# A shift mix and its two norms laid into the attentions on either side of it, in halves

**Profile.** How to read it: one execution, slowest core, us unless ns; L and a number is a source line. 1 busy time by engine, 2 the same in 40 slices (tenths; PEclk the granted TensorE clock), 3 DMA queues, 4 the chain that set the end, 5 groups by cost and what they waited for, 6 DMA issues and landing times.

```text
span 1036.6 us, 17704 instructions
## 1 busy us (share of the span) xinstructions
PE 878.6 (85%) x6398; PEld 584.3 (56%) x6398; DVE 674.6 (65%) x2551; ACT 451.1 (44%) x1037; POOL 283.7 (27%) x259
## 2 busy tenths in 40 slices
PE   4999998899999999998999981667922499899998
PEld 3788876566667666675556561223501343576646
DVE  3766756767576666656546359999999754645353
ACT  4655646555565564534144444122331244313360
POOL 0567770387677786830000000000000000000000
PEclk9999999999999999998889986788755598989999
DMA  8730000000000000000000000000000000000000
GB/s 240 158 69 2 1 2 1 1 2 1 2 1 1 1 1 2 1 1 0 1 1 2 1 2 1 1 1 1 1 0 1 2 2 1 1 1 2 1 2 21
DMA packets 25480, 13.65 MB, mean 13 GB/s; under 512 B 13097, under 2 KB 23729, under 8 KB 25394
## 3 DMA queue, kind: packets, MB, share of 16 engines
q1 hardware_dynamic: 25394, 12.52, 4.9%
HBM read 11.99 MB, written 0.52 MB: 12 GB/s over the span
## 4 chain that ended last, share of the span: by engine, by line
DVE 21%; PE 18%; issue 15%; ACT 1%; DVEq 0%; POOLq 0%
DVE w_found L2109 4%; DVE w_R L2052 4%; PE PS L1556 3%; PE PS L93 2%; DVE w_R L2050 2%; DVE w_found L2107 2%; DVE w_gated_keys L2105 2%; PE PS L2570 2%; PE PS L2556 1%; DVE w_left_or_diagonal L2048 1%; DVE w_up_or_diagonal L2043 1%; PE PS L1565 1%; PE PS L2243 1%; PE PS L2257 1%; PE PS L1616 1%
## 5 line engine op out<-in xcount | busy, mean ns | idle before, releaser
L820 POOL TENSOR_SCALAR wide_probs<-wide_probs,wide_inv 128x512 f32<-128x512 f32 x124 | 191.9, 1566 | 103.4 <-DVE wide_inv L708 103.4
L783 ACT ACTIVATE wide_probs<-PS,wide_nmax 128x512 f32<-128x512 f32 x128 | 87.1, 687 | 92.7 <-DVE wide_nmax L698 92.6
L553 POOL TENSOR_SCALAR wide_probs<-wide_probs,wide_inv 128x128 f32<-128x128 f32 (+1 forms) x120 | 89.4, 768 | 58.3 <-DVE wide_inv L447 58.3
L93 PE MATMUL PS<-constants 128*128 128x256 f32 x326 | 90.3, 405 | 6.6 <-DVEq L98 6.6
L698 DVE TENSOR_REDUCE wide_nmax<-PS 128x2 f32<-128x1024 f32 x64 | 75.4, 1219 | 13.0 <-PE PS L599 13.0
L608 PEld LDWEIGHTS PS<-constants,wide_probs 128*128 128x128 f32 x512 | 57.2, 141 | 29.6 <-issue 28.8
L513 ACT ACTIVATE wide_probs<-PS,wide_nmax 128x256 f32<-128x256 f32 (+1 forms) x128 | 52.3, 428 | 45.1 <-DVE wide_nmax L437 45.1
L93 PEld LDWEIGHTS PS<-constants 128*128 128x128 f32 x326 | 59.2, 199 | 22.6 <-DVEq L98 9.0
L1887 PE MATMUL PS<-w_up_or_diagonal,constants 128*128 128x512 f32 (+2 forms) x44 | 29.7, 766 | 47.4 <-DVE w_up_or_diagonal L2043 47.4
L608 PE MATMUL PS<-constants,wide_probs 128*128 128x128 f32 x512 | 68.2, 276 | 1.1 <-DVE wide_pT L702 1.1
L702 DVE COPY wide_pT<-PS 128x512 f32<-128x512 f32 x64 | 44.2, 691 | 30.7 <-PE PS L608 28.2
(11 more groups left out here) (443 smaller groups left out, 1985.6 us busy)
## 6 DMA issues: line engine op xcount, KB each, us to landing
ctx_by_lane<-ctx_dram SPq DMA_DIRECT2D x4, 256.0 KB, 7.0
top_w<-L_ffn_W_dram SPq DMA_DIRECT2D x2, 512.0 KB
constants<-constants_dram SPq DMA_DIRECT2D x1, 679.0 KB, 5.4
x<-x_dram SPq DMA_DIRECT2D x1, 512.0 KB, 4.2
l0x_wq<-L_xattn_Wq_dram SPq DMA_DIRECT2D x1, 512.0 KB, 9.1
l0x_wk<-L_xattn_Wk_dram SPq DMA_DIRECT2D x1, 512.0 KB, 5.6
l0x_wv<-L_xattn_Wv_dram SPq DMA_DIRECT2D x1, 512.0 KB, 6.7
l0x_bv<-L_xattn_bv_dram SPq DMA_DIRECT2D x1, 512.0 KB, 5.2
```

The source lines that it names most:

```text
L93: pe.matmul(self.PS[:, bank, 0:2 * P].rearrange("p (a d) -> p a d", a=2), self.ident, self.ident.unsqueeze(1).to_broadcast((P, 2, P)), sta ...
L553: scaled = pool.tensor_scalar(probs, probs, self.inverse(n)[:, qt, h:h + 1], None, ALU.mult)
L783: act.activation(self.probs(n, qt, h), PS[:, self.S[qt][h], :], ACT.Exp, bias=w.nmax[:, (2 * n + qt) % 4, h:h + 1], accum_out=w.sums[:, n ...
L820: scaled = pool.tensor_scalar(probs, probs, self.inverse(n, qt)[:, h:h + 1], None, ALU.mult)
```

**Starting point.**

| | us |
|---|---|
| median of 3 runs | 1032.7 (1028.84 to 1035.1) |
| time of the profiled execution | 1038.41 |
| its span, first to last instruction | 1036.6 |
| TensorE busy | 878.6 (85% of the span) |
| VectorE busy | 674.6 (65%) |
| ScalarE busy | 451.1 (44%) |
| GpSimd busy | 283.7 (27%) |
| mean granted TensorE clock | 0.906 of 2.4 GHz |

**Reference program.**

```python
x = x + causal_attention(layernorm(x), ctx)   # 16 heads of 64, keys and values from ctx
x = x + shift_mix(layernorm(x))
x = x + cross_attention(layernorm(x), ctx)    # 16 heads of 64, all 512 rows of ctx

def shift_mix(x):
    x_prev = concatenate([zeros((B, 1, C)), x[:, :-1, :]], axis=1)
    xr = mu_r * x + (1.0 - mu_r) * x_prev
    xk = mu_k * x + (1.0 - mu_k) * x_prev
    r = sigmoid(einsum('btc,dc->btd', xr, W_r))
    k_act = square(relu(einsum('btc,dc->btd', xk, W_k)))
    return r * einsum('btc,dc->btd', k_act, W_v)
```

**Patch.** Class `ShiftMix` becomes `MixFlow`. Its work, with the norm ahead of it and the norm behind it, is cut into two halves of two sequences each (f = 0 and 1) and into steps, and the steps are called from the lists of the two attentions. Half 0 stands in the causal attention: statistics at the end of period 8, `y` in 9, turning and shares in 10, shifts and product k in 11, square in 12, product r in 13, output product, gate and second statistics in 14, second `y` and turning at the end. Half 1 stands in the cross attention: statistics before its first period, `y` in 0, then 1, 2, 3, 4 for the products, 5 and 6 for the second norm, 7 for the second turning. The products of the mix use bank QV, at the end of a period's scores and before its `values`, so TensorE waits there until VectorE has taken the v out of it. The root of the norms goes from ScalarE to GpSimd (an addition and a power, `pool_root`), Sigmoid becomes a Tanh of half the argument with 1 added and a factor 0.5 in the addition, the mix's weights are turned at the start of the causal attention, and the squares of the context go one by one into the cross attention's periods 8 to 23. Two of the eight meetings, both norms between the attentions and their `keep_busy` products go. The five weight transfers keep their place in SyncE's list.

```diff
-    SHARED = (1, 2, 3, 6, 7)
+    SHARED = (1, 4, 5)
...
+class MixFlow:
...
+    def tensor_weights(self, pe, bank):
+        pe.wait_ge(self.loaded, 80)
+        for i in range(3):
+            mm = pe.transpose(bank[:, i * P:i * P + P], self.w_in[:, i, :], self.k.ident)
+        mm.then_inc(self.by_p, 1)
...
+    def tensor_turn(self, pe, f, bank, again=False):
+        self.wait_v(pe, "y_again" if again else "y", f)
+        for i, t in enumerate(self.tiles(f)):
+            mm = pe.transpose(bank[:, i * P:i * P + P], self.k.y[:, t, :], self.k.ident)
+        mm.then_inc(self.by_p, 1)
...
+    def tensor_k(self, pe, f, bank):
+        self.wait_v(pe, "weights", 0)
+        self.wait_v(pe, "shift_k", f)
+        self.wait_a(pe, "yT", f)
+        pe.matmul(bank, self.wT[:, 1, :], self.xk[:, 2 * f:2 * f + 2, :].rearrange("p b l -> p (b l)"), start=True, stop=True).then_inc(self.by_p, 1)
...
+    def tensor_r(self, pe, f, bank):
+        self.wait_v(pe, "shift_r", f)
+        self.wait_a(pe, "relu", f)
+        for i, t in enumerate(self.tiles(f)):
+            mm = pe.matmul(bank[:, i * P:i * P + P], self.xr[:, t // 2, (t % 2) * P:(t % 2) * P + P], self.wT[:, 0, :], start=True, stop=True)
+        mm.then_inc(self.by_p, 1)
+    def tensor_out(self, pe, f, bank):
+        self.wait_v(pe, "square", f)
+        self.wait_a(pe, "tanh", f)
+        for i, t in enumerate(self.tiles(f)):
+            mm = pe.matmul(bank[:, i * P:i * P + P], self.ka[:, t * P:t * P + P], self.wT[:, 2, :], start=True, stop=True)
+        mm.then_inc(self.by_p, 1)
...
+    def scalar_yT(self, act, f, bank, again=False):
+        self.wait_p(act, "turned_again" if again else "turned", f)
+        act.copy(self.k.yT[:, self.cols(f)], bank).then_inc(self.by_a, 1)
+    def scalar_relu(self, act, f, bank):
+        self.wait_p(act, "k", f)
+        act.activation(self.kr[:, self.cols(f)], bank, ACT.Relu).then_inc(self.by_a, 1)
+    def scalar_tanh(self, act, f, bank):
+        self.wait_p(act, "r", f)
+        act.activation(self.r[:, 4 * f:4 * f + 4, :], bank.rearrange("p (t d) -> p t d", t=4), ACT.Tanh, scale=0.5).then_inc(self.by_a, 1)
...
+    def vector_stats(self, v, f, again=False):
+        ln, x, more = self.k.ln, self.k.x, "_again" if again else ""
+        if again:
+            self.wait_v(v, "x", f)
+        for t in self.tiles(f):
+            done = v.bn_stats(ln.stats[:, t, :], x[:, t, :])
+        done.then_inc(self.by_v, 1)
+        self.wait_v(v, "stats" + more, f)
+        for t in self.tiles(f):
+            done = v.bn_aggr(ln.mv[:, t, :], ln.stats[:, t, :])
+        done.then_inc(self.by_v, 1)
+    def pool_root(self, pool, f, again=False):
+        ln, tiles = self.k.ln, slice(4 * f, 4 * f + 4)
+        self.wait_v(pool, "mean_var_again" if again else "mean_var", f)
+        pool.tensor_scalar(ln.rstd[:, tiles], ln.mv[:, tiles, 1], EPS, None, ALU.add).then_inc(self.by_g, 1)
+        self.wait_g(pool, "var_again" if again else "var", f)
+        pool.tensor_tensor(ln.rstd[:, tiles], ln.rstd[:, tiles], ln.half[:, tiles], ALU.pow).then_inc(self.by_g, 1)
+    def vector_y(self, v, f, again=False):
+        ln, k = self.k.ln, self.k
+        self.wait_g(v, "root_again" if again else "root", f)
+        for t in self.tiles(f):
+            done = v.tensor_scalar(k.y[:, t, :], k.x[:, t, :], ln.mv[:, t, 0:1], ln.rstd[:, t:t + 1], ALU.subtract, ALU.mult)
+        done.then_inc(self.by_v, 1)
...
+    def vector_shares(self, v, f):
+        self.wait_a(v, "yT", f)
+        self.wait_v(v, "mixes", 0)
+        for i, dst in ((1, self.xk), (0, self.xr)):
+            v.tensor_scalar(dst[:, 2 * f:2 * f + 2, :], self.half_yT(f), self.mu[:, i:i + 1], None, ALU.mult).then_inc(self.by_v, 1)
+    def vector_shifts(self, v, f):
+        yT = self.half_yT(f)
+        for i, dst, share in ((1, self.xk, "share_k"), (0, self.xr, "share_r")):
+            mixed = dst[:, 2 * f:2 * f + 2, 1:L]
+            self.wait_v(v, share, f)
+            v.scalar_tensor_tensor(mixed, yT[:, :, 0:L - 1], self.omu[:, i:i + 1], mixed, ALU.mult, ALU.add).then_inc(self.by_v, 1)
+    def vector_square(self, v, f):
+        self.wait_a(v, "relu", f)
+        v.tensor_tensor(self.ka[:, self.cols(f)], self.kr[:, self.cols(f)], self.kr[:, self.cols(f)], ALU.mult).then_inc(self.by_v, 1)
...
+    def vector_add(self, v, f, bank):
+        x, tiles = self.k.x, slice(4 * f, 4 * f + 4)
+        self.wait_p(v, "out", f)
+        self.wait_a(v, "tanh", f)
+        v.scalar_tensor_tensor(self.t[:, tiles, :], self.r[:, tiles, :], 1.0, bank.rearrange("p (t d) -> p t d", t=4), ALU.add, ALU.mult).then_inc(self.by_v, 1)
+        self.wait_v(v, "gated", f)
+        v.scalar_tensor_tensor(x[:, tiles, :], self.t[:, tiles, :], 0.5, x[:, tiles, :], ALU.mult, ALU.add).then_inc(self.by_v, 1)
...
+    TURN, K, R, OUT, AGAIN = 10, 11, 13, 14, 15
...
+            if m == self.TURN + 4:
+                mix.wait_a(pe, "yT", 0)
+            if m == self.K + 4:
+                mix.wait_a(pe, "relu", 0)
...
+            if m == self.R + 2:
+                mix.wait_a(pe, "tanh", 0)
...
+            if self.TURN <= m < self.AGAIN and m != 12:
+                pe.wait_ge(w.v_sb, 2 * m + 4)
+            if m == self.TURN:
+                mix.tensor_turn(pe, 0, spare)
+            elif m == self.K:
+                mix.tensor_k(pe, 0, spare)
+            elif m == self.R:
+                mix.tensor_r(pe, 0, spare)
+            elif m == self.OUT:
+                mix.tensor_out(pe, 0, spare)
             values(m)
+        mix.wait_v(pe, "gated", 0)
+        mix.tensor_turn(pe, 0, spare, again=True)
...
-            if b:
-                k.ln.vector_stats(v, self.norm_next, k.x, range(QT * b - QT, QT * b), QT * b - QT)
...
+        mix.vector_weights(v, PS[:, self.T[0], :])
...
+            if m == self.K:
+                mix.vector_shifts(v, 0)
...
+            if m == 8:
+                mix.vector_stats(v, 0)
+            elif m == 9:
+                mix.vector_y(v, 0)
+            elif m == self.TURN:
+                mix.vector_shares(v, 0)
+            elif m == 12:
+                mix.vector_square(v, 0)
+            elif m == self.OUT:
+                mix.vector_add(v, 0, spare)
+                mix.vector_stats(v, 0, again=True)
+        mix.vector_y(v, 0, again=True)
...
+            if m == self.TURN:
+                mix.scalar_yT(act, 0, spare)
+            elif m == self.K:
+                mix.scalar_relu(act, 0, spare)
+            elif m == self.R:
+                mix.scalar_tanh(act, 0, spare)
+        mix.scalar_yT(act, 0, spare, again=True)
...
+            if n == 20:
+                self.mix.pool_root(pool, 0)
...
+        self.mix.pool_root(pool, 0, again=True)
...
+    TURN, K, R, OUT, AGAIN = 1, 2, 3, 4, 7
...
+            if n % 16 == 0:
+                mix.wait_a(pe, "yT_again", n // 16)
...
+            if n == self.OUT + 4:
+                mix.wait_v(pe, "gated", 1)
             pe.matmul(PS[:, self.QV, 0:L], self.wq[:, r * P:r * P + P], k.yT[:, b * L:b * L + L], start=True, stop=True).then_inc(w.q_ps, 1)
+            pe.wait_ge(w.nm, n0 + max(n - 3, 0))
...
+            else:
+                pe.wait_ge(self.before.x_add, B + 1)
...
+            if n in (self.TURN, self.K, self.R, self.OUT, self.AGAIN):
+                pe.wait_ge(w.v_sb, n0 + n + 2)
+            if n == self.TURN:
+                mix.tensor_turn(pe, 1, spare)
+            elif n == self.K:
+                mix.tensor_k(pe, 1, spare)
+            elif n == self.R:
+                mix.tensor_r(pe, 1, spare)
+            elif n == self.OUT:
+                mix.tensor_out(pe, 1, spare)
+            elif n == self.AGAIN:
+                mix.tensor_turn(pe, 1, spare, again=True)
...
+        def add_bias(f):
+            rows = k.x[:, 4 * f:4 * f + 4, :]
+            mix.wait_v(v, "y_again", f)
+            v.tensor_tensor(rows, rows, self.bo[:, :].unsqueeze(1).to_broadcast((P, 4, P)), ALU.add).then_inc(self.x_add, 1)
...
-        v.tensor_tensor(k.x[:, :, :], k.x[:, :, :], self.bo[:, :].unsqueeze(1).to_broadcast((P, TILES, P)),
-                        ALU.add).then_inc(self.x_add, 1)
+        mix.vector_stats(v, 1)
+        add_bias(0)
...
+            if n == self.K:
+                mix.vector_shifts(v, 1)
...
+            if n == 0:
+                mix.vector_y(v, 1)
+            elif n == self.TURN:
+                mix.vector_shares(v, 1)
+            elif n == self.K:
+                mix.vector_square(v, 1)
+            elif n == self.OUT:
+                mix.vector_add(v, 1, spare)
+            elif n == 5:
+                mix.vector_stats(v, 1, again=True)
+            elif n == 6:
+                mix.vector_y(v, 1, again=True)
+                add_bias(1)
...
+                exponent(n + 2, 0, 0)
+            if n == self.TURN:
+                mix.scalar_yT(act, 1, spare)
+            elif n == self.K:
+                mix.scalar_relu(act, 1, spare)
+            elif n == self.R:
```

(32 more changed lines are left out.)

292 lines of the change are left out of this document (125 added, 167 removed).

**Predicted.** TensorE bounds both attentions, an engine-to-engine chain the join. Costs 4.1 + 4.05 + 6.15 + 0.9 = 15.2 us against 21.98 removed gain 6.8: 1032.7 - 6.8 = 1025.9, own range 1021 to 1030, wider range 1018 to 1033.

**Effect.** Change in run time: -1.0%.

The changed kernel took 1021.9 us, the median of 8 runs (1021.2 to 1026.3), beside 1033.8 for the kernel before in 8 runs (1028.8 to 1045.2). The ratio is 0.9895 with a 95% interval of 0.9861 to 0.9929: of 1033.8 that is 10.9 us faster, between 7.3 and 14.4. The ratio leaves out slow runs, those over 1.5% above the fastest of the same kernel, so it is not the quotient of the two medians. In a second series (experiment 5) it was 1023.6 against 1032.3, ratio 0.9896 (0.9862 to 0.9930). Forecast were 6.8 us and 1025.9, so the gain in total is larger than forecast, just beyond the interval.

What follows compares the result with a forecast made beforehand.

Steps and rivals of the forecast that it cites:

- shares, shifts, product k: Causal attention, periods 10 and 11: shares mostly covered, shifts ahead of `take_q` cost 0.7 us, product k 0.98.
- square, product r: Last periods of the causal attention: the square delays a copy TensorE waits for, 0.69 us; product r adds 0.98.
- VectorE waiting for GpSimd: Causal attention: bursts meeting GpSimd's scalings wait for them, 0.9 us taken, with 2.8 as upper bound.
- the join removed: Between the two attentions: the whole chain from last projection to first q product goes, 21.98 us.
- start of the cross attention: Before its first period: statistics of 1.13 us come and half a bias addition of 0.69 goes, 0.45.
- its four products, their bursts: Cross attention: TensorE pays its products in full, shifts and gate show with 0.3 us each; 4.16 together.
- second `y`, bias, turning: Late in the cross attention: second `y` with bias addition shows with 0.6 us, second turning costs 0.62.
- the one by which VectorE's bursts vanish: Rival, both attentions: added products give VectorE the time charged to it; 13 us gained, 1019.7; chance 0.15.
- The rival that took the rule as a loss on the path: Rival: bursts queue behind GpSimd's scalings at the upper bound; 4.9 us gained, 1027.8; chance 0.21.
- a granted clock under 1.00 between 150 and 200: Sign that the forecast is wrong: TensorE's clock is lowered in the profile between 150 and 200 us.
- the clock falls in the join: Rival: without filler TensorE pauses and its clock drops around the old join; 12 us lost, 1037.9; chance 0.10.
- The rival's loads: Rival: Tanh and the following exponentials load tables, 2 x 1.28 us per half; 1.7 gained, 1031.0; chance 0.07.

Runs made afterwards that it cites:

- experiment 5: The changed kernel again with no edit: median 1023.6 us against 1032.3 for the kernel before, ratio 0.9896.
- experiment 6: The changed kernel with VectorE's steps of the mix and norms moved into its idle times: 1019.5 us beside 1023.6 for the changed kernel.
- experiments 6 and 9: experiment 6, and its kernel with the start of the cross attention reordered (third q and third k taken earlier): 1016.2 us against 1031.9 for the kernel before.
- experiment 8: The changed kernel with twelve more `y` instructions in period 9 of the causal attention; one execution, no total; the sixteen cost 4.41 us.
- experiment 4: The changed kernel with VectorE's mix and norm steps on 16 columns; one execution, no total; the causal attention kept 4.48 of its 7.98 us growth.

**Why the prediction was right, and where it was off.**

| step | predicted | measured |
|---|---|---|
| weights at the start | 0.6 | 0.53 |
| statistics in period 8 | 0.6 | 0.51 |
| `y`, turning | 0.6 + 0.62 | 1.24 |
| shares, shifts, product k | 0.7 + 0.98 | 2.15 |
| square, product r | 0.69 + 0.98 | 1.32 |
| output product, wait for the v copy | 0.98 + 0.2 | 1.13 |
| gate, addition, second statistics | 1.2 | 1.10 |
| VectorE waiting for GpSimd | 0.9 | some 0.3 to 0.5, within the rows above |
| the join removed | -21.98 | -22.15 |
| start of the cross attention | 0.45 | 1.45, of it 0.9 the clock |
| its four products, their bursts | 4.16 | 3.83 |
| second `y`, bias, turning | 1.22 | 1.33 |
| squares | 0.3 | 0.0 |
| gain | 6.8 | 7.55 |

The measured steps are differences in the table of the values products; the join is the 14.17 of the first table and the 7.98 that the causal attention grew by.

**Right.** The join goes whole: 22.15 for 21.98. TensorE's products cost their length in sum, 3.73 for 3.76 in the causal attention (experiment 6); in the cross attention they cost 4.4 for 4.2 (3.83 by period 4 and 0.59 for the second turning, by experiments 6 and 9). The burst at the end of a period costs what exceeds 0.55, and experiment 6 shows the converse, that a burst in an idle time costs nothing. The root took 1.27, under the 1.9 allowed. Tanh loads nothing. Of the rivals, the one by which VectorE's bursts vanish forecast 13 us (13.7 with the 0.69 of the square, which its sum leaves out). The interval of the total takes that in, but the marks give 7.55, and moving the bursts in experiment 6 took 4.25 off the causal attention: they did cost, close to the 4.39 that the prediction has for them there without its 0.9.

**Luck in two of its signs.** The q product came at 170.09 where 170.2 was said, and the cross attention ended 6.47 earlier on the clock of the span, within the 6 to 7. Both contain the first q product's late start, 1.08, which is not the change's. Counted from that product, the q product of the cross attention came at 152.25 where 170.2 - 16.75 = 153.45 was said, and 7.55 was gained. Within the 7.98, too, errors cancel: shares, shifts and product k cost 2.15 for 1.68, the square with product r 1.32 for 1.67.

**Off: "VectorE waiting on GpSimd", 0.9.** The sum of the causal attention is 8.15 without it and 7.98 was measured, but it is not nothing. The sign of this rival, `y` or shares longer than 0.35, came: two `y` took 0.49 and 0.53, the shares 0.67 and 0.61 (for a share 0.35 was too low a mark: with little or no scaling beside it it takes 0.47 to 0.49). The four `y` are 0.15 longer together than the 1.10 predicted, the shares 0.32 longer than in experiment 8: 0.3 to 0.5 of the 0.9, if all of it is on the way, which only the shares' 0.31 in the table speaks for. The Trainium skill's page "SBUF — State Buffer", section "SBUF: two separate sides", says that one of the two engines blocks for the whole instruction of the other. No row here shows so clean a lock: in experiment 6 a share began 0.09 behind a scaling and ended before it (134.70 to 135.25 within 134.61 to 135.39), 0.08 longer than elsewhere, the scaling 0.19 longer. Nor is it always the same engine that pays: VectorE in the changed kernel, GpSimd with 1.24 in experiment 6, where it had idle time. The rival that took the rule as a loss on the path gave 4.9 of gain, and 7.55 came.

**Off: the start of the cross attention, 0.45.** It cost 1.45. The size of its bursts was right: 0.55 in experiment 8, where the clock stayed up. The other 0.9 is the clock's fall. So the sign "a granted clock under 1.00 between 150 and 200" came, and the rival "the clock falls in the join" happened, for one short stretch and at 0.9 us, where 13.6 us of slow work would have turned the sign.

**Off: the bursts of the cross attention, 1.2.** The 0.3 each for shifts and gate cost nothing: the steps from period 0 to period 4 are the same with these bursts cut (experiment 4). The second `y` with the bias addition cost 0.7 and not 0.6: from period 6 to period 7 the changed kernel pays 1.30 and experiment 6, which has both in idle times, 0.59.

**Off: the price of a table load, 1.28 each on the way.** The rival's loads do come with Sigmoid, and under a third of their time shows.

**Not in the prediction: what lies behind the cross attention.** Of the 10.9 us, 7.55 are the two attentions by the profiles. The rest, 3.3, lies within what the clock does to the later stages from one execution to the next (578.6 and 572.5 in the kernel before, 569.7 and 579.8 in the changed one). No term of the prediction stands for it. That it is luck alone is not shown: medians of the changed kernel lie 8.7 and 11.9 below those of the kernel before in the two series, and whether an earlier start favours some stage stays open. The late first q product (17.83 against 16.75) is outside the change: in the eleven profiles it lies between 16.32 and 17.92. TensorE's first product, which waits for the context, started at 11.60 against 11.01, and that is 0.59 of the 1.08.
